# A routed-expert layer whose gather, one-hot turn and slot gates take float32r operands instead of bf16

## The chip, the cores and the metric

The kernel runs on one core of one Trainium2 chip. The metric is the device time of one execution in microseconds (us), the median of three runs; lower is better. TensorE does the matrix products, VectorE, ScalarE and GpSimd the elementwise work, and SyncE issues most transfers. In the profile they are PE (matmuls), PEld (TensorE's loads of the stationary operand), DVE, ACT, POOL and SP.

## The reference

Three residual blocks on x of 4 x 128 tokens with 128 features: a causal cross-attention with two heads, a self-attention over the 4 positions with 16 heads, and a feed-forward layer of 8 experts in which each of the 512 tokens goes to two experts with a weight each.

```python
x = x + _L0_xattn_ref(_layernorm(x), ctx_1024, ctx_1024, Wq, Wk, Wv, Wp, bp)
x = x + _L0_attn_ref(_layernorm(x), w_tor, b_tor, in_proj_w, in_proj_b, out_w, out_b)
# the expert layer, of the normalised x
order = jnp.argsort(flat_idx)
tok = order // top_k
xs = xf[tok]
h = jax.nn.gelu(jax.lax.ragged_dot(xs, w1, tokens_per_expert), approximate=False)
ys = jax.lax.ragged_dot(h, w2, tokens_per_expert)
ys = ys * flat_w[order][:, None]
out = jnp.zeros_like(xf).at[tok].add(ys)
```

## The kernel before, in words

Tokens lie as t = 0 to 3 groups of 128 (one group for each position, one token for each partition). Every engine has its own program, written out by hand in the order in which it runs; the engines meet only at semaphores. No scheduler moves anything.

**The one-hot.** Each expert has 144 slots, so there are 1152 slots: 8 chunks of 128 (one for each expert) and a ninth chunk with the 16 overflow slots of all experts. `take[:, t, slot]` is 1 where token p of group t holds that slot. DVE makes it for each t in two comparisons (function `slots_taken`): 1024 columns at line 536 and 128 columns at line 540. Both are placed between other work: t = 0 during the cross-attention, t = 1 to 3 between the norm and the products of the self-attention.

**The turn (L895, L395).** For the way back, PE turns each of the 9 chunks by a product with an identity: for chunk k four products (one for each t), `take` chunk stationary, `ident_b` moving, into one of two PSUM banks in alternation; ACT copies each full bank (512 columns) to `takeT` at line 395. Before turn k, PE waits until ACT has emptied the bank used by turn k-2. ACT does turns 0 to 5, then the two exponentials of the self-attention (L412), then turns 6 to 8. PE does turns 0 to 5, then the slot gates, then turns 6 to 8. Behind each turn but number 5 stands one product that nobody reads, `keep_warm` (L794, 512 bf16 columns); behind the last stand three.

**The slot gates (L930).** POOL splits each token's gates (L298 to L310) into three bf16 parts. PE multiplies each chunk of `take` with them: 36 products with `take` stationary, 32 of them with 3 moving columns and 4 with 24. DVE sums the parts at L683, L711 and L721.

**The self-attention's end.** PE sums the weighted values (`summed(q)`, L955), which DVE (L665, L671) and POOL make; ACT copies each result to oT (L419), PE multiplies by the output weights (`through_out_w`, L962), and DVE adds the residual (L691).

**The third norm and the gather (L976).** For each t, DVE takes statistics (L565), mean and variance (L569), adds epsilon (L573); POOL raises to -0.5 (L345); DVE applies it (L577). The normalised rows are split into three bf16 parts: ACT rounds the first part (L423), DVE subtracts (L695), ACT rounds the second part (L425), DVE subtracts again for the third (L699). PE then gathers with the parts stationary and `take` moving: for each part and t three products, of 128, 512 and 512 columns, into three PSUM banks that add up over all 12 (t, part) pairs. The PSUM results are copied to xg (DVE L730 and L734, ACT L451), and the eight experts follow (L1006, L1017, L1027, L1035). After its fourth rstd POOL adds the last bias to x2 (L346).

All of the expert stage is as it stands in the listing and isn't touched.

Of the kernel before, what the change touches and what calls it, by code (L numbers as in the profile page):

```python
# [27 lines left out]
BF16 = mybir.dt.bfloat16  # L28


def perceiver_layer(nc, x, ctxT, w_cross, w_self, cols, in_bias, rows, exp_idx, exp_wt, w1, w2, out):
    S, B, D = x.shape
    XH, DK = 2, D // 2
    H, HD = 16, D // 16
    E, FF = w1.shape[1:]
# [5 lines left out]
    SLOTS = E * CAP  # L41
# [23 lines left out]
    TURN_BANK = [0, 7]  # L65
    GATE_BANK = 1

    GATHER_BANK = [0, 4, 5]
# [16 lines left out]
    with ExitStack() as ctx:  # L85
        def sb(name, shape, dt=F32):
            return ctx.enter_context(nc.sbuf_tensor(name, shape, dt))
# [92 lines left out]
        gate_r = sb("gate_r", [128, 2, S, E])  # L180
        shared = sb("shared", [128, 3, E])
# [16 lines left out]
        names = """x_in ctx_in ws_in route_in bias_in bqkv_zeroed rows_in most_done res_done out_done acc_done  # L198
        ident_zeroed ident_done ones_done ident_b_done half_done ones_b_done tri_done iota_done var_eps_done
        rstd_done idx_done mask_zeroed mask_done slot_done xbp_done tor_zeroed tor_done pick_done pickw_done  # L200
        gate_done gate_hi gate_rest gate_mid gate_rest2 gate3_done qkv_done qk_pool head4_done head2_done sc0_pool
        x1b_done expr_done pn_pool pv_pool pv2_pool x2b_done wc_in fold_ps fold_done kq_ps kq_done vp_ps vp_done
        score_done exp_done probT_ps probT_done wqkv_ps wqkv_done bqkv_ps bqkv_done turn_ps turn_done xnT_ps xnT_done
        qkv_ps scd_done expd_done oT_ps oT_done xn_done xn3_hi xn3_rest xn3_mid yT_ps hr_ps hr_done scatter_done
# [3 lines left out]
        x2_done xn3_lo slot_gate_done xg_done yT_done ys_ps ys_lo sum_ps""".split()  # L208
        s = {n: sem(n) for n in names}
# [35 lines left out]
        def _(pool):  # L245
# [8 lines left out]
            pool.wait_ge(s["ident_done"], 1)  # L254
            g.tensor_copy(ident_b[:], ident[:]).then_inc(s["ident_b_done"], 1)
            g.memset(half[:], -0.5).then_inc(s["half_done"], 1)
# [48 lines left out]
            pool.wait_ge(s["gate_rest"], 1)  # L305
            g.tensor_copy(gate3[:, :, 1], gate_r[:, 0]).then_inc(s["gate_mid"], 1)
            pool.wait_ge(s["gate_mid"], 1)
            g.tensor_tensor(gate_r[:, 1], gate_r[:, 0], gate3[:, :, 1], ALU.subtract).then_inc(s["gate_rest2"], 1)
            pool.wait_ge(s["gate_rest2"], 1)
            g.tensor_copy(gate3[:, :, 2], gate_r[:, 1]).then_inc(s["gate3_done"], 1)  # L310

# [38 lines left out]
        def _(act):  # L350
# [128 lines left out]
        def _(dve):  # L479
# [189 lines left out]
            def add_pairs(q):  # L669
# [12 lines left out]
            dve.wait_ge(s["gates_ps"], 1)  # L682
            v.tensor_tensor(shared[:], bank[GATE_BANK][:, 3 * E:6 * E].rearrange("p (g e) -> p g e", g=3),  # L683
                            owner[:].rearrange("p (o e) -> p o e", o=1).to_broadcast([128, 3, E]), ALU.mult)\
                .then_inc(s["gates_read"], 1)
# [6 lines left out]

            def split_rest(t):
                dve.wait_ge(s["xn3_hi"], t + 1)
                v.tensor_tensor(xn3_r[:, t], xn[2][:, t], xn3[:, t, 0], ALU.subtract).then_inc(s["xn3_rest"], 1)  # L695

            def split_low(t):
                dve.wait_ge(s["xn3_mid"], t + 1)
                v.tensor_tensor(xn3[:, t, 2], xn3_r[:, t], xn3[:, t, 1], ALU.subtract).then_inc(s["xn3_lo"], 1)  # L699

            for w in range(S + 3):
                if 0 < w <= S:
                    norm_mv(2, w - 1)
                if w < S and w != 1:
                    residual_2(w)
                if 0 < w <= S:
                    norm_eps(2, w - 1)
                if w == 1:
                    residual_2(1)
                if w == 0:  # L710
                    v.tensor_reduce(slot_gate[:, 0:E], bank[GATE_BANK][:, 0:3 * E].rearrange("p (k g) -> p k g", g=3), AX.X, ALU.add)\  # L711
                        .then_inc(s["gates_read"], 1)
                if 1 < w <= S + 1:
                    split_rest(w - 2)
                if w > 2:
                    split_low(w - 3)
# [70 lines left out]
        def _(pe):  # L787
# [96 lines left out]
            def chunk(t, k):  # L884

                return take[:, t, k * CHUNK:(k + 1) * CHUNK]

            def turn(k):

                if k > 1:  # L890
                    pe.wait_ge(s["turn_done"], k - 1)
                for t in range(S):
                    if k == 0:
                        pe.wait_ge(s["take_done"], 2 * (t + 1))
                    last = mm(bank[TURN_BANK[k % 2]][:, t * B:(t + 1) * B], chunk(t, k), ident_b[:], start=True, stop=True)  # L895
                last.then_inc(s["turn_ps"], 1)
# [26 lines left out]
            def slot_gates_by_chunk():  # L923

                pe.wait_ge(s["gate3_done"], 1)
                for n in range(SC):
                    for t in range(S):
                        cols, gates = ((slice(3 * n, 3 * n + 3), gate3[:, t, :, n]) if n < E else
                                       (slice(3 * E, 6 * E), gate3[:, t].rearrange("p g e -> p (g e)")))
# [5 lines left out]
            pe.wait_ge(s["ident_b_done"], 1)  # L935
            pe.wait_ge(s["xnT_done"], S)
# [36 lines left out]
            def gather(t, part):  # L973
                pe.wait_ge(s[("xn3_hi", "xn3_mid", "xn3_lo")[part]], t + 1)
                for n, lo, hi in ((0, MAIN, SLOTS), (1, 0, MAIN // 2), (2, MAIN // 2, MAIN)):
                    last = mm(bank[GATHER_BANK[n]][:, 0:hi - lo], xn3[:, t, part], take[:, t, lo:hi],  # L976
                              start=(t == 0 and part == 0), stop=(t == S - 1 and part == 2))
                    if t == S - 1 and part == 2:
                        last.then_inc(s["xg_ps"], 1)
# [149 lines left out]
```

## Time and profile before

| | us |
|---|---|
| median of 3 runs | 79.17 (79.15 to 80.37) |
| the profiled execution, its own time | 79.42 |
| its span, first to last instruction | 77.7 |
| around the span | 1.7 |
| mean granted TensorE clock | 0.974 of full |

Busy in the span: PE 64.8 us (83%), PEld 46.5, DVE 52.0 (67%), ACT 33.6, POOL 25.0. A share of busy time is a mean over stages with different limits, so each stage has to be read by itself. A row of the profile names the line of the kernel, the engine, the operation, output and input tiles, and shapes (partitions x elements). "x4" is a count. "Idle before" is the time that the engine stood still just before, with what ended it. A matmul's duration includes its way through the array, so successive matmuls overlap in the rows: what one costs in a stream is the distance between two starts. f32 matmuls stand as two rows of the trace each.

### The profile page before, as it was taken

To read this page: it belongs to the slowest core of one execution; us is meant where nothing else is said; L and a number is where in the kernel's file an instruction comes from. 1 tells how busy PE (TensorE), PEld (TensorE's weight loads), DVE (VectorE), ACT (ScalarE), POOL (GpSimd) and SP (SyncE) were. 2 spreads that over 40 slices of the span, in tenths; PEclk is the share of its full clock that TensorE was granted. 3 is DMA by queue.
4 is the path that set the end of the run, shared out by engine and by line. 5 is a ranking of instruction groups with operands and counts; after the bars stand their busy time and mean duration, and the time that the engine had idled before them with its cause. 6 is when DMAs were issued, how large, how long until landed. Compare 5 with 4: busy or idle time off the path is not lost.

```text
span 77.7 us, 1442 instructions
## 1 busy us (share of the span) xinstructions
PE 64.8 (83%) x479; PEld 46.5 (60%) x482; DVE 52.0 (67%) x177; ACT 33.6 (43%) x98; POOL 25.0 (32%) x61
## 2 busy tenths in 40 slices
PE   5998899999974299398989978979999999996800
PEld 1154687565530249266843336959999999995600
DVE  1154999999989999999889944035444444448630
ACT  3306368971532195731244276714624614613300
POOL 5408998234647993093143900000000000000000
PEclk9999999999999999957999999999999999999998
DMA  1998999994000000000000000000000000000022
GB/s 8 255 322 180 322 335 413 415 424 173 8 0 0 0 0 4 0 0 0 0 0 8 0 0 0 0 0 0 0 0 8 0 4 0 0 0 8 0 73 79
DMA packets 3628, 5.91 MB, mean 76 GB/s; under 512 B 673, under 2 KB 2338, under 8 KB 3618
## 3 DMA queue, kind: packets, MB, share of 16 engines
q1 hardware_dynamic: 3474, 5.52, 20.9%
q10 hardware_dynamic: 144, 0.26, 1.6%
q8 instruction: 6, 0.10, 0.5%
q14 instruction: 4, 0.03, 0.1%
HBM read 5.52 MB, written 0.26 MB: 74 GB/s over the span
## 4 chain that ended last, share of the span: by engine, by line
PE 39%; DVE 10%; ACT 3%; issue 3%; POOL 2%; POOLq 1%; DVEq 0%; ACTq 0%
PE bank L1006 11%; PE bank L1017 9%; PE bank L1035 7%; PE bank L955 4%; PE bank L1027 3%; DVE xn L577 2%; PE bank L976 2%; POOL rstd L345 2%; PE bank L794 2%; PE bank L962 1%; DVE yT L740 1%; DVE ys L744 1%; DVE x L691 1%; ACT ys L443 1%; DVE acc L772 1%
## 5 line engine op out<-in xcount | busy, mean ns | idle before, releaser
L1006 PE MATMUL bank<-xg,w_sb 128*128 128x144 f32 x64 | 9.4, 292 | 0.3 <-DVE xg L734 0.3
L1017 PE MATMUL bank<-hid,w_sb 128*128 128x144 f32 x64 | 9.2, 286 | 0.0
L1006 PEld LDWEIGHTS bank<-xg,w_sb 128*128 128x128 f32 x64 | 8.3, 191 | 0.7 <-issue 0.7
L1017 PEld LDWEIGHTS bank<-hid,w_sb 128*128 128x128 f32 x64 | 8.4, 191 | 0.0
L443 ACT ACTIVATE ys<-ys 128x128 bf16<-128x128 f32 x9 | 2.7, 309 | 12.6 <-DVE ys L744 12.6
L1035 PE MATMUL bank<-ys,takeT 128*128 128x128 bf16 x108 | 7.6, 219 | 0.1
L976 PE MATMUL bank<-take,xn 128*128 128x512 bf16 (+1 forms) x35 | 6.5, 326 | 0.8 <-ACT xn L423 0.5
L1035 PEld LDWEIGHTS bank<-ys,takeT 128*128 128x128 bf16 x108 | 6.6, 98 | 0.6 <-ACT ys L443 0.2
L895 PE MATMUL bank<-ident_b,take 128*128 128x128 bf16 x36 | 3.8, 226 | 3.8 <-DVE take L540 1.7
L436 ACT ACTIVATE hid<-bank 128x288 f32<-128x288 f32 x16 | 6.4, 398 | 0.6 <-PE bank L1006 0.4
L740 DVE COPY yT<-bank 128x144 f32<-128x144 f32 x8 | 3.3, 418 | 4.7 <-PE bank L1017 4.7
L395 ACT ACTIVATE takeT<-bank 128x512 bf16<-128x512 f32 x9 | 4.9, 592 | 2.6 <-PE bank L895 2.5
L895 PEld LDWEIGHTS bank<-ident_b,take 128*128 128x128 bf16 x36 | 2.3, 98 | 6.0 <-ACT takeT L395 2.6
L744 DVE TENSOR_SCALAR ys<-bank,slot_gate 128x128 f32<-128x128 f32 x9 | 3.1, 350 | 3.4 <-PE bank L1027 3.3
L976 PEld LDWEIGHTS bank<-take,xn 128*128 128x128 bf16 x36 | 2.4, 97 | 4.6 <-ACT xn L423 1.9
L536 DVE TENSOR_TENSOR take<-slot_no,code 128x1024 bf16<-128x1024 bf16 x4 | 4.9, 1214 | 0.0
L748 DVE TENSOR_TENSOR ysr<-ys 128x128 f32<-128x128 f32 x9 | 2.6, 292 | 3.0 <-ACT ys L443 3.0
L314 POOL TENSOR_TENSOR rstd<-var_eps,half 128x1 f32<-128x1 f32 x4 | 3.1, 786 | 4.3 <-DVE var_eps L573 4.3
L798 PE MATMUL bank<-const-float32-0.0 128*32 128x512 f32 (+1 forms) x6 | 3.8, 807 | 0.8 <-PEq L1122 0.8
L577 DVE TENSOR_SCALAR xn<-x,mv,rstd 128x128 f32<-128x128 f32 x8 | 3.8, 476 | 0.7 <-POOL rstd L314 0.3
L752 DVE TENSOR_TENSOR ys<-ysr,ys 128x128 bf16<-128x128 f32 x9 | 2.6, 291 | 2.4 <-ACT ys L447 2.3
L345 POOL TENSOR_TENSOR rstd<-var_eps,half 128x1 f32<-128x1 f32 x4 | 2.4, 608 | 5.4 <-DVE var_eps L573 5.4
(139 smaller groups left out, 137.2 us busy)
## 6 DMA issues: line engine op xcount, KB each, us to landing
w_sb<-in_w SPq DMA_DIRECT2D x8, 512.0 KB, 8.3
ws_sb<-in_w_self SPq DMA_DIRECT2D x1, 320.0 KB, 4.4
wc_sb<-in_w_cross ACTq DMA_DIRECT2D x1, 256.0 KB, 3.1
x_sb<-in_x SPq DMA_DIRECT2D x1, 256.0 KB, 3.9
ctx_sb<-in_ctxT SPq DMA_DIRECT2D x1, 256.0 KB, 4.2
out<-acc SPq DMA_DIRECT2D x2, 128.0 KB, 2.7
row_sb<-in_rows SPq DMA_DIRECT2D x1, 192.0 KB, 4.4
idx_sb<-in_exp_idx SPq DMA_DIRECT2D x1, 4.0 KB, 3.8
```

The lines of the kernel that those rows point to most:

```text
L345: g.tensor_tensor(rstd[2][:, t:t + 1], var_eps[2][:, t:t + 1], half[:, 0:1], ALU.pow).then_inc(s["rstd_done"], 1)
L395: a.activation(takeT[:, k], bank[TURN_BANK[k % 2]][:], ACT.Copy).then_inc(s["turn_done"], 1)
L436: a.activation(hidr[:, e % 2, 2 * c:2 * c + 2], bank[HR_BANK[e][c]][:, 0:2 * CAP].rearrange("p (c n) -> p c n", c=2), ACT.Gelu).then_inc(s ...
L536: v.tensor_tensor(take[:, t, 0:MAIN].rearrange("p (e n) -> p e n", e=E), slot_no[:].rearrange("p (o n) -> p o n", o=1).to_broadcast([128, ...
L577: v.tensor_scalar(xn[n][:, t], src[:, t], mv[n][:, t, 0:1], rstd[n][:, t:t + 1], ALU.subtract, ALU.mult).then_inc(s["xn_done"], 1)
L740: v.tensor_copy(yT[:, :, e], bank[YT_BANK][:, 0:CAP]).then_inc(s["yT_done"], 1)
L744: v.tensor_scalar(ys[:, k % 3], bank[YS_BANK[k]][:, 0:D], slot_gate[:, k:k + 1], None, ALU.mult).then_inc(s["ys_done"], 1)
L895: last = mm(bank[TURN_BANK[k % 2]][:, t * B:(t + 1) * B], chunk(t, k), ident_b[:], start=True, stop=True)
L976: last = mm(bank[GATHER_BANK[n]][:, 0:hi - lo], xn3[:, t, part], take[:, t, lo:hi], start=(t == 0 and part == 0), stop=(t == S - 1 and par ...
L1006: last = mm(bank[HR_BANK[e][c // 2]][:, c % 2 * CAP:(c % 2 + 1) * CAP], w1_sb[:, e, c * 128:(c + 1) * 128], xg[:, e], start=True, stop=True)
L1017: last = mm(bank[YT_BANK][:, 0:CAP], w2_sb[:, e, c], hidr[:, e % 2, c], start=(c == 0), stop=(c == FC - 1))
L1035: last = mm(bank[SUM_BANK[t]][:, 0:D], takeT[:, k, t * B:(t + 1) * B], ys3[:, k % 3, part], start=(k == 0 and part == 0), stop=(k == SC - ...
```

## The change

`take`, the identity used by the turn, and the split gates become float32r, a 4-byte type. The normalised rows are split into two float32r parts (ACT copies the first, DVE subtracts for the second) instead of three bf16 parts, and the gates into two. The gather then has 8 (t, part) pairs and not 12, the gate products have 2 or 16 moving columns and not 3 or 24, and POOL has three operations fewer. The turned one-hot `takeT`, the scatter and the experts keep their types.

```diff
-        ident_b = sb("ident_b", [128, 128], BF16)
+        ident_r = sb("ident_r", [128, 128], F32R)
-        take = sb("take", [128, S, SLOTS], BF16)
+        take = sb("take", [128, S, SLOTS], F32R)
-        gate3 = sb("gate3", [128, S, 3, E], BF16)
+        gate2 = sb("gate2", [128, S, 2, E], F32R)
-        xn3 = sb("xn3", [128, S, 3, D], BF16)
-        xn3_r = sb("xn3_r", [128, S, D])
+        xn2p = sb("xn2p", [128, S, 2, D], F32R)
...
-            g.tensor_copy(gate3[:, :, 0], gate[:]).then_inc(s["gate_hi"], 1)
+            g.tensor_copy(gate2[:, :, 0], gate[:]).then_inc(s["gate_hi"], 1)
             pool.wait_ge(s["gate_hi"], 1)
-            g.tensor_tensor(gate_r[:, 0], gate[:], gate3[:, :, 0], ALU.subtract).then_inc(s["gate_rest"], 1)
...
+            g.tensor_tensor(gate2[:, :, 1], gate[:], gate2[:, :, 0].bitcast(F32), ALU.subtract).then_inc(s["gate2_done"], 1)
...
-                a.activation(xn3[:, t, 0], xn[2][:, t], ACT.Copy).then_inc(s["xn3_hi"], 1)
-                act.wait_ge(s["xn3_rest"], t + 1)
-                a.activation(xn3[:, t, 1], xn3_r[:, t], ACT.Copy).then_inc(s["xn3_mid"], 1)
+                a.activation(xn2p[:, t, 0], xn[2][:, t], ACT.Copy).then_inc(s["xn2p_hi"], 1)
...
-                v.tensor_tensor(xn3_r[:, t], xn[2][:, t], xn3[:, t, 0], ALU.subtract).then_inc(s["xn3_rest"], 1)
-                v.tensor_tensor(xn3[:, t, 2], xn3_r[:, t], xn3[:, t, 1], ALU.subtract).then_inc(s["xn3_lo"], 1)
+                v.tensor_tensor(xn2p[:, t, 1], xn[2][:, t], xn2p[:, t, 0].bitcast(F32), ALU.subtract).then_inc(s["xn2p_lo"], 1)
...
-                    last = mm(bank[TURN_BANK[k % 2]][:, t * B:(t + 1) * B], chunk(t, k), ident_b[:], start=True, stop=True)
+                    last = mm(bank[TURN_BANK[k % 2]][:, t * B:(t + 1) * B], chunk(t, k), ident_r[:], start=True, stop=True)
...
             for w in range(S + 1):
-                if w:
-                    gather(w - 1, 1)
                 if w < S:
                     gather(w, 0)
                 if w:
-                    gather(w - 1, 2)
+                    gather(w - 1, 1)
```

On PE, at the start of the gather, the rows of before are these (`xn3_hi`, `xn3_mid` and `xn3_lo` are the semaphores of the three parts; a row of 128 columns and one of 2 x 512 are one (t, part) pair).

```order
L976 MATMUL bank<-take,xn 128x128 [waits xn3_hi,turn_done]
L976 MATMUL bank<-take,xn 128x512 x2
L976 MATMUL bank<-take,xn 128x128 [waits xn3_mid]
L976 MATMUL bank<-take,xn 128x512 x2
L976 MATMUL bank<-take,xn 128x128 [waits xn3_hi]
L976 MATMUL bank<-take,xn 128x512 x2
L976 MATMUL bank<-take,xn 128x128 [waits xn3_lo]
L976 MATMUL bank<-take,xn 128x512 x2
```

At the same place the changed kernel has these.

```order
L961 MATMUL bank<-take,xn2p 128x128 [waits xn2p_hi,turn_done]
L961 MATMUL bank<-take,xn2p 128x512 x2
L961 MATMUL bank<-take,xn2p 128x128 [waits xn2p_hi]
L961 MATMUL bank<-take,xn2p 128x512 x2
L961 MATMUL bank<-take,xn2p 128x128 [waits xn2p_lo]
L961 MATMUL bank<-take,xn2p 128x512 x2
```

The second part's pair (`xn3_mid`) is gone; the last part of t still stands behind the first part of t + 1, and behind the first part of t = 3 there are two pairs where there were three.

On DVE, in the round of the third norm that takes statistics for t = 3, before:

```order
L569 BN_AGGR mv<-stats 128x2
L691 TENSOR_TENSOR x<-bank,x1b 128x128
L573 TENSOR_SCALAR var_eps<-mv 128x1
L695 TENSOR_TENSOR xn_r<-xn 128x128
L699 TENSOR_TENSOR xn<-xn_r,xn 128x128
L565 BN_STATS stats<-x 128x6
L577 TENSOR_SCALAR xn<-x,mv,rstd 128x128
```

and in the changed kernel:

```order
L560 BN_AGGR mv<-stats 128x2
L682 TENSOR_TENSOR x<-bank,x1b 128x128
L564 TENSOR_SCALAR var_eps<-mv 128x1
L686 TENSOR_TENSOR xn2p<-xn,xn2p 128x128
L556 BN_STATS stats<-x 128x6
L568 TENSOR_SCALAR xn<-x,mv,rstd 128x128
```

One subtraction stands between the epsilon of one group and the application of the norm, where there were two. Turns, gates and keep-warm products keep their order and their number.

## Rows read from the trace of the kernel before

**Rows 1.** Chain of waits, turn stage to experts: start us, us, what.
```profile
33.09 1.28 PE bank L794 x3
34.37 1.90 PE bank L955 x8
...
36.30 0.28 ACT oT L419
...
37.12 1.16 PE bank L955 x8
...
38.73 0.30 DVE x L691
...
41.45 0.67 POOL rstd L345
...
45.12 1.75 PE bank L976 x10
...
46.89 0.29 DVE xg L730
```

**Rows 2.** Timeline: start, us, engine, line, what, [idle before <-releaser].
```profile
28.10 0.40 PE L895 MATMUL bank<-ident_b,take 128*128 128x128 bf16 x4
...
29.18 0.40 PE L895 MATMUL bank<-ident_b,take 128*128 128x128 bf16 x4
29.42 1.09 PE L930 MATMUL bank<-gate,take 128*128 128x3 bf16 x36
30.36 0.82 PE L895 MATMUL bank<-ident_b,take 128*128 128x128 bf16 x8
...
32.57 0.52 PE L895 MATMUL bank<-ident_b,take 128*128 128x128 bf16 x4 [1.17 <-ACT takeT L395]
...
36.66 0.75 DVE L671 TENSOR_TENSOR pv<-pv 128x256 f32<-128x256 f32 x2
```

**Rows 3.** Stretches: busy time by engine (instructions), then granted clock, DMA share, GB/s.
```profile
29.30:32.70 3.40, 2.18 (x53) 1.78 (x52) 3.13 (x12) 2.10 (x6) 0.59 (x1) 1.00 0.01 2
32.70:36.10 3.40, 3.40 (x15) 2.47 (x13) 3.37 (x7) 0.90 (x2) 2.37 (x3) 0.50 0.00 0
```

**Rows 4.** One line's instructions: ns min/median/max, first and last start.
```profile
L930 PEld LDWEIGHTS bank<-gate,take x36: 95/96/98, 29.4 to 30.3; 128*128 128x128 bf16 x36
L847 PEld LDWEIGHTS bank<-ident,prob x8: 138/142/143, 11.4 to 16.4; 128*128 128x128 f32 x8
L847 PE MATMUL bank<-ident,prob x8: 272/272/273, 11.6 to 16.5; 128*128 128x128 f32 x8
L857 PEld LDWEIGHTS bank<-vp_sb,probT x16: 186/191/192, 12.5 to 17.9; 128*128 128x128 f32 x16
L875 PEld LDWEIGHTS bank<-ws_sb,btor_sb x2: 79/80/82, 15.1 to 15.1; 128*1 128x1 f32 x2
L811 PE MATMUL bank<-ctx_sb,fold_sb x4: 592/592/667, 6.1 to 7.5; 128*128 128x512 f32 x4
```

**Rows 5.** Timeline again: two f32 transposes of 128 columns each.
```profile
11.64 0.38 PE L847 MATMUL bank<-ident,prob 128*128 128x128 f32 x2
```

**Rows 6.** Groups by form: shapes xcount | busy us, mean ns | idle before.
```profile
L976 PE MATMUL bank<-take,xn 128*128 128x512 bf16 x23 | 6.2, 379 | 0.1
```

**Rows 7.** The one-hot's comparisons on DVE, one line's instructions, and a like f32 group.
```profile
L536 DVE TENSOR_TENSOR take<-slot_no,code x4: 1210/1211/1225, 12.1 to 24.5; 128x1024 bf16<-128x1024 bf16 x4
L540 DVE TENSOR_TENSOR take<-over_no,code x4: 219/500/1008, 13.2 to 25.6; 128x128 bf16<-128x128 bf16 x4
L583 DVE TENSOR_TENSOR qk<-qkv 128x128 f32<-128x128 f32 x1 | 0.3, 277 | 0.0
```

**Rows 8.** Timeline at the fourth group of the third norm.
```profile
43.37 1.26 POOL L346 TENSOR_TENSOR x2b<-x,row_sb 128x512 f32<-128x512 f32 x1
...
43.44 1.28 DVE L577 TENSOR_SCALAR xn<-x,mv,rstd 128x128 f32<-128x128 f32 x1
...
45.12 2.16 PE L976 MATMUL bank<-take,xn 128*128 128x128 bf16 x12 [0.52 <-ACT xn L423]
```

More of the change, by code:

```diff
@@ L28 @@
 BF16 = mybir.dt.bfloat16
+F32R = mybir.dt.float32r
 def perceiver_layer(nc, x, ctxT, w_cross, w_self, cols, in_bias, rows, exp_idx, exp_wt, w1, w2, out):
@@ L174, in perceiver_layer @@
         over_no = sb("over_no", [128, CAP - CHUNK, E], BF16)
[L175 removed]
+        take = sb("take", [128, S, SLOTS], F32R)
         takeT = sb("takeT", [128, SC, S * B], BF16)
         owner = sb("owner", [128, E])
[L179 to L181 removed]
+        gate2 = sb("gate2", [128, S, 2, E], F32R)
+        shared = sb("shared", [128, 2, E])
         slot_gate = sb("slot_gate", [128, SC])
[L183 to L184 removed]
+        xn2p = sb("xn2p", [128, S, 2, D], F32R)
         xg = sb("xg", [128, E, CAP])
@@ L207, in perceiver_layer @@
         x1_done qk_done sc0_done sc_done scm_done exps_done pn_done pv_done pv2_done gates_ps gates_read so_ps
-        x2_done xn3_lo slot_gate_done xg_done yT_done ys_ps ys_lo sum_ps""".split()
+        x2_done xn2p_lo slot_gate_done xg_done yT_done ys_ps ys_lo sum_ps""".split()
         s = {n: sem(n) for n in names}
@@ L254, in _ @@
             pool.wait_ge(s["ident_done"], 1)
-            g.tensor_copy(ident_b[:], ident[:]).then_inc(s["ident_b_done"], 1)
+            g.tensor_copy(ident_r[:], ident[:]).then_inc(s["ident_r_done"], 1)
             g.memset(half[:], -0.5).then_inc(s["half_done"], 1)
@@ L682, in _ @@
             dve.wait_ge(s["gates_ps"], 1)
-            v.tensor_tensor(shared[:], bank[GATE_BANK][:, 3 * E:6 * E].rearrange("p (g e) -> p g e", g=3),
-                            owner[:].rearrange("p (o e) -> p o e", o=1).to_broadcast([128, 3, E]), ALU.mult)\
+            v.tensor_tensor(shared[:], bank[GATE_BANK][:, 2 * E:4 * E].rearrange("p (g e) -> p g e", g=2),
+                            owner[:].rearrange("p (o e) -> p o e", o=1).to_broadcast([128, 2, E]), ALU.mult)\
                 .then_inc(s["gates_read"], 1)
@@ L691, in residual_2 @@
                 v.tensor_tensor(x2[:, t], bank[SO_BANK[t]][:, 0:D], x1b[:, t], ALU.add).then_inc(s["x2_done"], 1)
-            def split_rest(t):
-                dve.wait_ge(s["xn3_hi"], t + 1)
-                v.tensor_tensor(xn3_r[:, t], xn[2][:, t], xn3[:, t, 0], ALU.subtract).then_inc(s["xn3_rest"], 1)
             def split_low(t):
-                dve.wait_ge(s["xn3_mid"], t + 1)
-                v.tensor_tensor(xn3[:, t, 2], xn3_r[:, t], xn3[:, t, 1], ALU.subtract).then_inc(s["xn3_lo"], 1)
-            for w in range(S + 3):
+                dve.wait_ge(s["xn2p_hi"], t + 1)
+                v.tensor_tensor(xn2p[:, t, 1], xn[2][:, t], xn2p[:, t, 0].bitcast(F32), ALU.subtract).then_inc(s["xn2p_lo"], 1)
+            for w in range(S + 2):
                 if 0 < w <= S:
@@ L710, in _ @@
                 if w == 0:
-                    v.tensor_reduce(slot_gate[:, 0:E], bank[GATE_BANK][:, 0:3 * E].rearrange("p (k g) -> p k g", g=3), AX.X, ALU.add)\
+                    v.tensor_reduce(slot_gate[:, 0:E], bank[GATE_BANK][:, 0:2 * E].rearrange("p (k g) -> p k g", g=2), AX.X, ALU.add)\
                         .then_inc(s["gates_read"], 1)
[L713 to L716, printed above, removed]
+                if w > 1:
+                    split_low(w - 2)
                 if w < S:
@@ L923, in slot_gates_by_chunk @@
             def slot_gates_by_chunk():
-                pe.wait_ge(s["gate3_done"], 1)
+                pe.wait_ge(s["gate2_done"], 1)
                 for n in range(SC):
                     for t in range(S):
-                        cols, gates = ((slice(3 * n, 3 * n + 3), gate3[:, t, :, n]) if n < E else
-                                       (slice(3 * E, 6 * E), gate3[:, t].rearrange("p g e -> p (g e)")))
+                        cols, gates = ((slice(2 * n, 2 * n + 2), gate2[:, t, :, n]) if n < E else
+                                       (slice(2 * E, 4 * E), gate2[:, t].rearrange("p g e -> p (g e)")))
                         last = mm(bank[GATE_BANK][:, cols], chunk(t, n), gates, start=(t == 0), stop=(t == S - 1))
@@ L934, in _ @@
             pe.wait_ge(s["warm_done"], 1)
-            pe.wait_ge(s["ident_b_done"], 1)
+            pe.wait_ge(s["ident_r_done"], 1)
             pe.wait_ge(s["xnT_done"], S)
@@ L973, in gather @@
             def gather(t, part):
-                pe.wait_ge(s[("xn3_hi", "xn3_mid", "xn3_lo")[part]], t + 1)
+                pe.wait_ge(s[("xn2p_hi", "xn2p_lo")[part]], t + 1)
                 for n, lo, hi in ((0, MAIN, SLOTS), (1, 0, MAIN // 2), (2, MAIN // 2, MAIN)):
-                    last = mm(bank[GATHER_BANK[n]][:, 0:hi - lo], xn3[:, t, part], take[:, t, lo:hi],
-                              start=(t == 0 and part == 0), stop=(t == S - 1 and part == 2))
-                    if t == S - 1 and part == 2:
+                    last = mm(bank[GATHER_BANK[n]][:, 0:hi - lo], xn2p[:, t, part], take[:, t, lo:hi],
+                              start=(t == 0 and part == 0), stop=(t == S - 1 and part == 1))
+                    if t == S - 1 and part == 1:
                         last.then_inc(s["xg_ps"], 1)
```

12 lines of the change are left out of this document (3 added, 9 removed).

## The prediction

> **What bounds the kernel now.** I read the chain of waits first, since only what lies on it moves the end. Three pieces of it touch the change. In the turn stage PE is on it from 33.09: keep-warm products, then the sums of the weighted values, then the output weights [rows 1]. From 38.73 to 45.12 the third norm goes round DVE and POOL group by group. From 45.12 to 46.87 it is PE's gather, ten of its products, and behind the first copy at 46.89 the experts follow, which the change doesn't touch. So the end moves by as much as that copy moves.
>
> The timeline of the turn stage shows what sets the pace there [rows 2]: turns start at 28.10 and, two turns later, at 29.18, which is 0.54 apart, while PE has only four turning products and one keep-warm product to do in that time. ACT's copies pace it and PE has room. The 36 gate products take 0.94 us (29.42 to 30.36), then PE stands still for 1.17 us before the last turn, since ACT does its exponentials first. The stretches show the granted clock at 1.00 up to 32.7 and at 0.50, the 1.2 GHz level, from 32.7 to 36.1, right behind that idle time [rows 3].
>
> **Prices of a product.** A bf16 product of 512 columns takes 379 ns [rows 6]; the keep-warm products and those of the gather are of this form. An f32 one of 512 columns takes 592 ns for each of its two rows, one of 128 columns 272 ns [rows 4]: 320 ns for 384 columns, 0.83 ns a column. The same 166 ns of way through the array taken off (272 less 128 x 0.83), bf16 is 213 ns for 512 columns, 0.42 a column, or 53 ns for 128. A plain f32 product thus costs four times a bf16 one: two rows at half pace.
>
> No row shows float32r. The nearest are the f32 transposes, which read 4-byte operands too and stand as one row: two of them take 0.38 us together [rows 5], 272 ns each [rows 4], so their starts are 0.11 apart, 0.83 ns a column. The stationary load has its own price. With one column it takes 80 ns, a transpose's 142, an f32 product's 191, bf16's 96 [rows 4]. Above the one-column load that is 62 ns for a 4-byte load of 128 columns by the transpose and 111 by the f32 product (107 in a stream of f32 products, 128 x 0.83), and at most 26 ns in bf16, since the gate products, a load each, run 26 ns apart (0.94 us over 36) [rows 2].
>
> Turns are 128 columns wide: I take 107 ns, between 53 (as bf16) and 214 (as plain f32). Gate products are all load: I take 62 to 107 ns, between 26 and 214 (two loads of 107). The gather moves 512 columns: I take the bf16 pace, 0.42 ns a column, because the transposes' load brings in 128 4-byte columns in 62 ns, 0.48 a column, so operands of that size can be read at nearly that pace. That is a choice, since the load is not the moving side. Its other ends are 0.83 (the transpose) and 1.67 (plain f32).
>
> The Trainium skill bears on both. "TensorE: Matmul & The Clock Gate", section "LDWEIGHTS (loading the stationary operand)", prices a load at its columns over 1.2 GHz, and its section on weight-path modes gives the fast load to 128 columns of any type but FP32. By it, if float32r counts as FP32, a gate product is 107 ns, an estimate from that page, and the turn stage loses the 0.65 us worked out below. The trace agrees for bf16 and plain f32, but the transposes' load of 142 ns is shorter than that rule makes it. "FP8 and Floating Point Precision", section "TensorE Precision Notes", has true FP32 in four passes and a reduced-precision FP32 that is read as 4 bytes and cut; one pass of it would be the bf16 pace I took for the gather. No row here shows it.
>
> **The change, step by step.**
>
> *Gather.* Behind the arrival of the last first part (45.12) PE does pairs for two earlier arrivals and the last ones: four pairs of 1152 columns before, three after. Before, the first bank is complete after three pairs and the small product of the fourth; after, after two. A pair is 1152 x 0.42 = 0.48 us, or 0.53 if the 128-column product costs 107. So 3 x 0.48 + 0.05 becomes 2 x 0.48 + 0.05 or 2 x 0.53 + 0.11: gain 0.48 to 0.32, I take **-0.4**. The low part is ready in time: behind 45.12 it is one subtraction, some 0.28 us as an f32 operation of that size [rows 7], and PE reaches it after 46.
>
> *Norm.* The second subtraction (DVE) and the second copy (ACT) of each group go. The chain runs through POOL's power (41.45, 0.67 us) [rows 1]; DVE's subtractions stand beside it, so this gives **0**. Were that cover gone, 0.28 us for each of two groups would count. The fourth group's application is long, 1.28 us, beside POOL's addition of 1.26 us that began at 43.37 [rows 8], and in the new order it still is.
>
> *One-hot.* The large comparison takes 1211 ns for 1024 columns; an f32 operation of 128 takes 277 [rows 7], so the 896 columns between them cost 1.04 ns each: it runs at the f32 pace already, and 4-byte output should not change it. The small one takes 219 ns at least where f32 takes 277: 0.06 each, 0.24 for four if nothing hides it. Its longest (1008) waits for something else than its own columns. DVE is on the way to the sums, so I take **+0.1**, between 0 and 0.24.
>
> *Gates on POOL.* Three small operations fewer. PE's gate products at 29.42 show no idle time before them [rows 2], so nobody waited for the gates: 0.
>
> *Turn stage.* PE's share of a turn goes from 4 x 0.053 + 0.213 = 0.43 us to 4 x 0.107 + 0.213 = 0.64, above ACT's pace of 0.54. Over the five turns before the gates that is 0.5 us: gates begin at 29.9 and not 29.42. They take 36 x 0.062 = 2.2 or 36 x 0.107 = 3.85: to 32.1 or 33.8. The 1.17 us of idle are eaten, since ACT will have emptied its banks. Then three turns and five keep-warm products, 3 x 0.43 + 5 x 0.213 = 2.35: the sums can start at 34.5 or at 36.1.
> When would they have to? The second group's sum started at 37.12, right behind DVE's first pair addition (36.66 and half of 0.75: 37.04) [rows 1, 2]. Ahead of it come the first sum (8 x 0.107 = 0.86), the way through the array 0.17, ACT's oT 0.28, two hops of under 0.05, and the issue of the output weights 0.21: 1.6 us. So a start up to 35.5 costs nothing, and one at 36.1 costs 0.65 us, which everything behind it takes over: PE's second sum, the residual of the second group (38.73) and the norm. With the turns as taken this is 0 to 0.65 us; I take **+0.3**.
>
> Sum, against the profiled execution's 79.42 us: 79.42 - 0.4 + 0 + 0.1 + 0.3 = 79.4. That execution is 0.25 above the median of 79.17. I put the time at **79.4**, its own range 78.9 to 80.1.
>
> **Rivals.**
>
> *The clock stays low (slower).* Before, the clock fell at 32.7, behind a stretch in which PE had narrow products and then nothing [rows 2, 3]. After, it has up to 3.85 us of products with 2 columns there. Against: PE does not stand still. Should the clock be at half from 32.7 to 36.1, work that is left doubles: with the gates at 107 ns, 26 are done by 32.7; the other 10 take 2.1 us, one turn 0.86 and a keep-warm 0.43, which is 36.1; the rest at full clock takes 2 x 0.43 + 4 x 0.213 = 1.7. The sums start at 37.8, 2.3 us late; a second such stretch makes it 4. That gives 79.1 + 2.3 to 79.1 + 4, 81.4 to 83.1. With gates of 62 ns the sums start at 36.2, 0.7 late. It decides when the sums start after 37.2 (35.5 and 1.7 us). Chance 0.22.
>
> *Small products at the plain f32 price (slower).* Turns of 214 ns take 0.86 + 0.21 = 1.07 each, 0.53 above ACT's pace, and put the gates at 32.1; gates of 107 end at 35.9 and the sums start 3 x 0.86 + 1.07 later, at 39.6, 4.1 us late: 83.2. With gates of 214 it is 8 us late: 87. For it: plain f32 does this at 128 columns. Against: transposes of the same width don't. Chance 0.14.
>
> *The gather at two cycles a column.* A pair is then 0.96 us. The first five from 40.1 take until 45.3, with one short wait, so the backlog is 0.15 us, and the last copy waits for 2 x 0.96 + 0.11 and not for 3 x 0.48 + 0.05: 0.54 more. 79.42 + 0.15 + 0.5 + 0.4 = 80.4. Chance 0.10. (At the plain f32 pace eight pairs take 15.4 us where 6.8 lie between 40.1 and 46.9, some 8 us more.)
>
> *DVE gets in ahead of POOL (faster).* Were the norm's fourth application to start before POOL's addition, it would take about 0.3 us and not 1.28: 78.4. It decides at 43.37, and DVE was only there at 43.44, behind the same power of POOL's that frees the addition [rows 8]. Chance 0.04.
>
> **Numbers.** The hidden case has 0.48 and 0.02 is left for anything else, the plain f32 gather among it. About 2% is what a measurement of this kernel can tell from no change, so under 77.6 (79.17 less 1.6) is faster and over 80.8 slower. Faster would need several gains together: 0.03. Slower holds the clock and f32 cases, a part of the gather's, and the rest: 0.42. The range runs from 78.5 (both gains and nothing lost, a little more) to 83.3 and leaves out the dearest f32 prices.
>
> **What would show it.** Starts of the turning products 107 ns apart (53 or 214 refute it); 36 gate products in 2.2 to 3.85 us; gather rows of 512 columns at 379 ns (592 would be the slow pace); the granted clock between 32 and 40 us; the first sum's start against 35.5; from the fourth first part to the first xg copy 1.35 us in place of 1.77. I am wrong first of all if a gate product costs more than 107 ns, or if the clock falls in the middle of them and stays.

## The result and the profile after

| | before | after |
|---|---|---|
| median, us | 79.32 (79.15 to 80.37) | 90.27 (89.11 to 90.88) |
| profiled execution, its own time | 79.42 | 90.63 |
| its span | 77.7 | 88.9 |
| mean granted TensorE clock | 0.974 | 0.885 |

The ratio is 1.130 with an interval of 1.122 to 1.137: 13% slower, and far above the range that was given. Here and below, medians are of all executions of a kernel, while a ratio leaves out those more than 1.5% above its fastest, so that it can lie up to 1% beside the ratio of the medians. All four executions of the changed kernel had a mean granted clock of 0.881 to 0.897.

The page of the changed kernel has these slice rows for PE and for the granted clock (40 slices of 2.2 us, in tenths). At 5 the clock is at its 1.2 GHz level.

```profile
PE   6958999998726999999998979688899999997910
...
PEclk9999999999996555555557999999999999999999
```

The stretches of the trace (busy us by engine, then the granted clock) from the end of the one-hot to the sums show PE working without a gap, at half clock:

```profile
27.40:33.70 6.30, 6.25 (x26) 5.80 (x27) 5.42 (x14) 2.98 (x5) 1.96 (x3) 0.50 0.00 0
33.70:41.20 7.50, 7.50 (x38) 7.50 (x37) 5.51 (x11) 0.99 (x3) 2.37 (x3) 0.50 0.00 0
41.20:46.00 4.80, 4.80 (x20) 3.98 (x20) 0.17 (x1) 1.79 (x3) 0.00 (x0) 0.50 0.00 0
...
48.00:58.00 10.00, 8.12 (x43) 6.01 (x44) 6.31 (x27) 3.54 (x9) 3.68 (x5) 1.00 0.01 2
```

Before, the clock was at half for 3.4 us [rows 3]; now it is from 27.4 to 47.9, 20.5 us, and it falls at the end of PE's wait for the last one-hot, ahead of nearly all the turns, not behind the gates. The chain of waits (start us, us, what) now runs through turns and gates; before, it ran through DVE and ACT in that stage and reached PE only at 32.57, with the last turn [rows 2]:

```profile
24.84 1.96 DVE take L527
26.80 0.61 DVE take L531
27.45 0.47 PE bank L880
27.92 0.45 PE bank L779
28.38 0.75 PE bank L880 x4
...
33.92 7.59 PE bank L915 x36
41.51 0.95 PE bank L880 x4
...
46.16 1.72 PE bank L940 x8
...
54.78 1.31 DVE xn L568
...
56.48 1.49 PE bank L961 x7
57.99 0.29 DVE xg L715
```

L880 is the turn, L915 the gates, L779 the keep-warm product, L940 the sums, L961 the gather. The first xg copy went from 46.89 to 57.99, 11.10 us, and the span grew by 11.2. Three stations split it (before, then after):

- last product of turn 0, which waits for the last one-hot comparison: 26.69, 27.45: **+0.76**, of it 0.13 because the first comparison began later;
- from there to the first sum: 34.16 less 26.69 is 7.47, 45.96 less 27.45 is 18.51: **+11.04**;
- from the first sum to the copy: 12.73, 12.03: **-0.70**. The gather's last stretch gave 0.26 of it; most of the rest is that DVE's additions had long been done when the sums came.

PE stands still nowhere in the 18.51 us, and all of it is at half clock. This estimate splits it. At full clock the same work would take half, 9.3, or a little more, since turns at full clock take 0.67 and not 0.60 us with their keep-warm product (a later run): 5 x 0.07 more, 9.6. So about 2 us of the 11.04 is what the wider operands cost in themselves, and about 9 us is the clock.

The instructions by source line in the trace after show the load (PEld) that sets the price of a narrow product; the numbers are shortest, median and longest in ns, and the last row is the gather's group of 512 columns alone (count, busy us, mean ns, idle before):

```profile
L915 PEld LDWEIGHTS bank<-gate,take x36: 333/333/333, 33.6 to 41.1; 128*128 128x128 f32 x36
L880 PEld LDWEIGHTS bank<-ident_r,take x36: 186/333/353, 24.9 to 44.3; 128*128 128x128 f32 x36
L961 PEld LDWEIGHTS bank<-take,xn2p x24: 186/189/192, 51.4 to 57.8; 128*128 128x128 f32 x24
L961 PE MATMUL bank<-take,xn2p x24: 220/394/453, 51.4 to 58.1; 128*128 128x512 f32 x16, 128*128 128x128 f32 x8
L961 PE MATMUL bank<-take,xn2p 128*128 128x512 f32 x16 | 5.0, 421 | 0.0
```

A load takes 186 to 192 ns at full clock, which is plain f32's 191 and not the transposes' 142 [rows 4]. There is one row for each product, where plain f32 has two. The 36 gate products take 7.59 us, 211 ns each at half clock, where each took 26 ns before [rows 2]. The gather's rows of 512 columns have a mean of 421 ns against bf16's 379 [rows 6]: nearer to bf16's than to plain f32's 592 for each of two rows [rows 4]. (The median of 394 mixes both widths.)

### The profile page after: what moved, and what is told of

The parts are those of the page before. It is cut to its first block, busy times and chain, and to the rows that moved or that the text cites. A ratio compares the mean times of both kernels' runs of the same rounds, so it can differ in the third digit from the quotient of the medians.

```text
span 88.9 us, 1410 instructions
## 1 busy us (share of the span) xinstructions
PE 75.6 (85%) x470; PEld 60.6 (68%) x470; DVE 52.5 (59%) x173; ACT 32.9 (37%) x94; POOL 23.7 (27%) x58
## 4 chain that ended last, share of the span: by engine, by line
PE 57%; DVE 22%; POOL 5%; DMA 5%; issue 4%; ACT 3%; POOLq 1%; DVEq 0%; ACTq 0%
PE bank L989 9%; PE bank L915 9%; PE bank L1000 8%; PE bank L880 7%; PE bank L1018 7%; PE bank L779 5%; DMA x_sb<-in_x 5%; DVE take L527 3%; DVE xn L568 3%; PE bank L940 3%; PE bank L1010 2%; PE bank L825 2%; PE bank L961 2%; POOL rstd L307 2%; DVE stats L556 2%
## 5 line engine op out<-in xcount | busy, mean ns | idle before, releaser
L880 PE MATMUL bank<-ident_r,take 128*128 128x128 f32 x36 | 10.5, 456 | 2.8 <-DVE take L531 2.0
L880 PEld LDWEIGHTS bank<-ident_r,take 128*128 128x128 f32 x36 | 9.4, 324 | 4.2 <-DVE take L531 2.2
L388 ACT ACTIVATE takeT<-bank 128x512 bf16<-128x512 f32 x9 | 5.4, 597 | 15.1 <-PE bank L880 15.1
L915 PEld LDWEIGHTS bank<-gate,take 128*128 128x128 f32 x36 | 7.8, 333 | 0.0
L915 PE MATMUL bank<-gate,take 128*128 128x2 f32 (+1 forms) x36 | 7.8, 352 | 0.0
L961 PE MATMUL bank<-take,xn2p 128*128 128x512 f32 (+1 forms) x24 | 5.6, 371 | 1.5 <-ACT xn2p L416 1.4
L779 PE MATMUL bank<-warm 128*128 128x512 bf16 x10 | 6.1, 647 | 0.0
L961 PEld LDWEIGHTS bank<-take,xn2p 128*128 128x128 f32 x24 | 3.6, 189 | 3.3 <-ACT xn2p L416 2.7
L527 DVE TENSOR_TENSOR take<-slot_no,code 128x1024 fp32r<-128x1024 bf16 x4 | 5.7, 1422 | 0.0
L682 DVE TENSOR_TENSOR x<-bank,x1b 128x128 f32<-128x128 f32 x4 | 1.1, 276 | 7.2 <-PE bank L947 7.2
```

The costliest lines, as they stand in the source:

```text
L388: a.activation(takeT[:, k], bank[TURN_BANK[k % 2]][:], ACT.Copy).then_inc(s["turn_done"], 1)
L527: v.tensor_tensor(take[:, t, 0:MAIN].rearrange("p (e n) -> p e n", e=E), slot_no[:].rearrange("p (o n) -> p o n", o=1).to_broadcast([128, ...
L779: mm(bank[WARM_BANK][:], warm[:, 0:128], warm[:], start=True, stop=True)
L961: last = mm(bank[GATHER_BANK[n]][:, 0:hi - lo], xn2p[:, t, part], take[:, t, lo:hi], start=(t == 0 and part == 0), stop=(t == S - 1 and pa ...
```

## The experiments

All medians stand against runs of the kernel before on the same chip: 79.41 us for the first four kernels, 79.21 for the next four, 79.24 for the last four. The profiled executions differ in when the first one-hot comparison begins (12.0 to 13.7 us); where two traces are compared below, their times are counted from there.

Two theories stood at the start: **clock** (narrow 4-byte products leave the granted clock at half, and that is most of the loss) and **price** (a float32r product simply costs more, and that is most of it). A third part was open: what the one-hot's 4 bytes do on DVE.

### Back to bf16 for turn and gates, float32r gather kept

The upper two bytes of a 4-byte 0 or 1 are a bf16 0 or 1, so turn and gates can read the stored float32r one-hot as bf16, in steps of two.

```diff
+            def chunk_b(t, k):
+                return take[:, t, k * CHUNK:(k + 1) * CHUNK].bitcast(BF16).rearrange("p (n two) -> p n two", two=2)[:, :, 1]
-        last = mm(..., chunk(t, k), ident_r[:], ...)      # turn
+        last = mm(..., chunk_b(t, k), ident_b[:], ...)
-        last = mm(..., chunk(t, n), gates, ...)           # gates, gate2
+        last = mm(..., chunk_b(t, n), gates, ...)         # gate3 in bf16
```

> Gather in two float32r parts as changed; the turn and the slot gates read the upper halves of the same 4-byte one-hot as bf16 (every second element), with the bf16 identity and three bf16 gate parts of before. Theory (price and clock of the float32r turns and gates, 107 ns a product at full clock, 211 at half): gates back to 26 ns a product, first sum not after 35, 79.1 us (78.7 to 79.7), faster than before by the gather's 0.26 at most. Rival (DVE's 4-byte one-hot and its turns at the port shared with POOL carry the loss): stays above 80.5 us.

Measured 80.98 (80.58 to 81.84), ratio 1.019 (1.011 to 1.027). So 9.3 of the 11 us are gone and lie in turn and gates together. But it is not below before, as was expected: 1.6 us are left, where the gather should have given something back. Its profiled execution was at half clock twice, for 3.4 us from 29.2 and again from 39.4. Its timeline shows the large comparison of the last group (L534 here) behind a POOL product:

```profile
24.96 1.00 POOL L318 TENSOR_TENSOR qk<-qkv 128x384 f32<-128x384 f32 x1 [0.37 <-ACT qkv L406]
25.00 2.04 DVE L534 TENSOR_TENSOR take<-slot_no,code 128x1024 fp32r<-128x1024 bf16 x1
```

### Only the gates, only the turn, back to bf16

`turn_f32r` has only the gates' half of the edit above, `gates_f32r` only the turn's.

> Changed kernel with only the slot gates back in bf16 (three parts, upper halves of the one-hot); turns stay float32r. Theory that the gates' narrow products keep the clock at half: granted clock back at full soon after 31, five turns at a pace of 0.64 us, gates 0.94 us, first sum by 35: 79.3 us (79.0 to 80.2). Rival, the wait for the one-hot ahead of the turns is what fells the clock and turns alone hold it low: 81 to 83 us.

> Changed kernel with only the turn back in bf16; gates stay float32r with 2 parts. Theory that the gates' narrow products keep the clock at half: 36 products at 211 ns, 7.6 us, first sum at 39 to 42, 84 to 87 us, most of the 11 us. Rival, price alone at full clock: 36 at 107 ns, 3.85 us, first sum at 35.5 to 36, 79.3 to 80 us.

Gates back, turn in float32r: 83.07 (80.90 to 84.64), where the execution at a mean clock of 0.991 took 80.9 and those at 0.914 to 0.934 took 83.0 to 84.6. So the theory that only the gates hold the clock low missed (79.3 was expected), and one and the same kernel is 2.1 to 3.7 us slower in the executions with the lower clock. Turn back, gates in float32r: 84.49 (84.13 to 85.18), ratio 1.064 (1.056 to 1.071), at 0.933 to 0.938. Above the 80.98 with both back that is 2.1 and 3.5 us, together 5.6 of the 9.3 between 80.98 and 90.27. The parts don't add up: together they cost 3.7 us more than one by one. With a fixed price for each product only the cover makes such a difference, the time that the sums can start late at no cost; each part alone could use it, and it is 1.3 us (34.2 to 35.5). A clock that stays low longer can do the rest. The stretch of the kernel with the float32r turn, then three stretches and the gates' load of the other:

```profile
29.70:39.90 10.20, 10.20 (x73) 8.94 (x73) 9.00 (x22) 4.30 (x9) 2.38 (x4) 0.50 0.00 0
```

```profile
27.90:31.30 3.40, 3.13 (x19) 2.25 (x21) 3.40 (x8) 2.25 (x4) 1.96 (x3) 0.50 0.00 0
31.30:34.70 3.40, 3.40 (x35) 3.32 (x33) 3.13 (x12) 1.73 (x5) 0.00 (x0) 1.00 0.00 0
34.70:41.60 6.90, 6.68 (x35) 5.71 (x36) 4.49 (x9) 1.79 (x3) 2.37 (x3) 0.51 0.00 0
L919 PEld LDWEIGHTS bank<-gate,take x36: 190/192/333, 31.8 to 36.5; 128*128 128x128 f32 x36
```

With bf16 turns the clock was lost too, at 27.9, but it was back at 31.3, ahead of the gates; it fell again at 34.7, inside the float32r gates. With float32r turns it stayed at half for 10.2 us, through the bf16 gates.

### Filler products that hold the clock

`keep_warm(1)` is one bf16 product of 512 columns that nobody reads, 213 ns of PE's time at full clock. Against the changed kernel, with nothing taken out:

```diff
+                        if t == S - 1:
+                            keep_warm(8)        # turn 0, ahead of the wait for the last one-hot
                         pe.wait_ge(s["take_done"], 2 * (t + 1))
...
                     for t in range(S):          # gates
                         ...
+                    keep_warm(1)                # behind each four gate products
```

> Changed kernel with more PE work: 8 bf16 products of 512 columns in the wait for the last one-hot, and one after every four gate products (9). Clock theory: granted clock stays at full from 25 to 45, gate products 107 ns apart, gates with their fillers 5.8 us, first sum at 39: 82.8 us (82 to 84) in spite of 3.6 us of added work. Rival, float32r products cost 0.2 us each whatever the clock: 91 us or more.

Measured 83.48 (82.73 to 87.32), ratio 1.048 (1.037 to 1.058): **17 products more, and 6.8 us faster than the changed kernel**. The executions at 82.73, 83.47 and 83.48 had a mean clock of 0.999 to 1.000. The profiled one, at 87.32, lost the clock half way through the gates, and shows both levels in the same code:

```profile
27.70:31.40 3.70, 3.67 (x28) 3.34 (x29) 3.70 (x8) 2.99 (x5) 1.94 (x3) 1.00 0.00 0
31.40:34.70 3.30, 3.30 (x30) 3.17 (x30) 2.99 (x13) 1.11 (x3) 0.13 (x1) 1.00 0.00 0
34.70:38.50 3.80, 3.80 (x19) 3.45 (x17) 3.80 (x5) 0.00 (x0) 2.25 (x3) 0.50 0.00 0
```

```profile
32.62 0.34 PE bank L917 x4
32.96 0.26 PE bank L779
...
36.27 0.65 PE bank L917 x4
36.92 0.47 PE bank L779
```

(stretches, then the chain; L917 is the gates.) Four gate products and a filler take 0.60 us at full clock, 0.17 more than 4 x 0.107, and 1.12 at half. The turns at the start of the same chain, still at full clock, begin 0.63 and 0.72 apart in alternation: the 0.67 used above. In the full-clock executions the loss against before is 3.3 to 4.1 us. An estimate from the terms gives 3.6: wider products 2.0, nine fillers among the gates 9 x 0.17 = 1.5, one-hot 0.76, less 0.70. It gives 2.8 if the first eight products of the sums, which took 1.72 us at half clock in the trace behind the 0.70, take 0.86; none of the full-clock executions was profiled. The measured loss, with more products than the changed kernel has, settles price against clock.

Each place alone:

> Changed kernel with the 8 filler products in the wait for the last one-hot only, none between the gate products. If the wait alone fells the clock: full clock through turns and gates, 81.3 us (81 to 82.5). If the gates do it by themselves: full clock through the first turns, half from inside the gates on, 86 to 89.

> Changed kernel with the 9 fillers between gate products only, none in the wait for the one-hot. The clock falls near 27 as in the changed kernel and comes back inside the gates, after one or two stretches of 3.4 us: 84 to 87 us. If gates with fillers still keep it low: 91 to 93.

Fillers in the wait alone: 86.43 (85.49 to 87.11), mean clock 0.938 to 0.939. As expected if the gates lose the clock by themselves (86 to 89), five turns ran at full clock, and it fell inside the 36 gate products (5.90 us). Fillers among the gates alone: 92.05 (91.44 to 92.63), ratio 1.158 (1.151 to 1.166), which is 1.8 us above the changed kernel and where 84 to 87 was expected of the clock theory. The clock had fallen at 30.2, before the gates began at 33.7, and the fillers did not bring it back:

```profile
28.70:33.90 5.20, 5.20 (x26) 4.84 (x28) 5.10 (x14) 2.98 (x5) 1.90 (x3) 0.65 0.00 0
33.90:44.10 10.20, 10.20 (x47) 9.39 (x47) 5.95 (x14) 0.99 (x3) 2.38 (x3) 0.50 0.00 0
```

So both places are needed, and even then only three executions of five kept the clock; a wide product behind each four narrow ones can keep it but did not restore it. Why it did not is open.

### The one-hot in 4 bytes alone

The kernel before, with `take` declared float32r and every reader (turn, gates, gather) on the upper halves as bf16. PE's work is as before.

```diff
-        take = sb("take", [128, S, SLOTS], BF16)
+        take = sb("take", [128, S, SLOTS], F32R)
```

> The kernel before with only the one-hot stored as float32r; turn, gates and gather read its upper halves as bf16, all else as before. Theory (DVE's small comparison gets 60 ns longer, so POOL's product for the fourth group reaches the shared port first and DVE's large comparison takes 2034 ns instead of 1210, some 1.0 us on DVE's way to the sums): 80.4 us (80.0 to 81.2), large comparison of the fourth group near 2034 ns. Rival (the 1.6 us of the previous mixed kernel came from the clock or the gather): 79.3 to 79.6, comparison at 1210.

Measured 81.32 (80.03 to 82.03), ratio 1.018 (1.007 to 1.029). The two kernels' groups for the large comparison, the changed type first and the kernel before behind it (count, busy us, mean ns, idle before):

```profile
L537 DVE TENSOR_TENSOR take<-slot_no,code 128x1024 fp32r<-128x1024 bf16 x4 | 5.7, 1421 | 0.0
```

```profile
L536 DVE TENSOR_TENSOR take<-slot_no,code 128x1024 bf16<-128x1024 bf16 x4 | 4.9, 1214 | 0.0
```

Three of the four are as they were; the last takes 2.03 us. DVE's weighting of the values starts 1.04 us later and the first xg copy 1.12 later, counted from the first comparison. The clock was at 1.00 all through the turn stage of this execution. So the one-hot in 4 bytes makes 1.1 of the hybrid's 1.6 us. It is two meetings with POOL, not one. The last two comparisons together take 0.5 us more, since in the kernel before the small one had waited for POOL (1.01 us). The rest comes behind them, at DVE's product of 512 columns: before, it began 0.06 us ahead of POOL's addition x1b; with the one-hot in 4 bytes, here and in the changed kernel, it comes behind that addition and takes 1.46 us. The rows of before, then those of the changed kernel:

```profile
28.08 0.67 DVE L583 TENSOR_TENSOR qk<-qkv 128x512 f32<-128x512 f32 x1
28.14 1.74 POOL L328 TENSOR_TENSOR x1b<-x,row_sb 128x512 f32<-128x512 f32 x1
```

```profile
28.17 1.27 POOL L321 TENSOR_TENSOR x1b<-x,row_sb 128x512 f32<-128x512 f32 x1
...
28.53 1.46 DVE L574 TENSOR_TENSOR qk<-qkv 128x512 f32<-128x512 f32 x1
```

### The order at the port

"Port" is only a name here for what the rows show: of a DVE and a POOL operation that meet, the later one waits for the other. If the 2.03 us come from POOL's product getting in 0.04 us ahead, holding that product back should bring 1.21 again.

```diff
                 if t == S - 1:
+                    pool.wait_ge(s["take_done"], 2 * S)     # POOL, ahead of its last qk product
```

> Float32r gather with bf16 turn and gates, and POOL starts its product for the fourth group only after DVE's last comparison. Theory (order at the port): comparison back at 1210 ns, 79.2 us (78.7 to 79.8), 1 to 1.5 us under the version without the wait. Rival (the order at the port doesn't matter, 4-byte writes do): 80.6 to 81.

> Control: the kernel before with the same wait on POOL. DVE already came first there, by 0.02 us, and its last small comparison (1008 ns) then waited for POOL: with the wait 0.22 to 0.28 us, so DVE may gain up to 0.7 us on the way to the sums: 78.6 to 79.4. If the order at the port gives nothing: 79.4.

In the hybrid the comparison is back at 1.21 us, and POOL comes behind it:

```profile
26.04 1.21 DVE L536 TENSOR_TENSOR take<-slot_no,code 128x1024 fp32r<-128x1024 bf16 x1
...
27.18 0.28 DVE L540 TENSOR_TENSOR take<-over_no,code 128x128 fp32r<-128x128 bf16 x1
...
27.60 1.38 POOL L320 TENSOR_TENSOR qk<-qkv 128x384 f32<-128x384 f32 x1 [1.96 <-DVE take L540]
```

Counted from the first comparison, the weighting starts 0.15 us after that of before (1.11 without the wait) and the first xg copy 0.08 ahead. The wait moves POOL's addition x1b behind DVE's product as well, so it ends both meetings. The median moved less than the trace: 80.59 (79.72 to 81.25), ratio 1.011 (1.004 to 1.018), where 79.2 was expected and the hybrid had 1.019 (1.011 to 1.027). The place is shown by the trace; the intervals overlap, so the gain in time is not. The control, the same wait in the kernel before, gives 79.50, ratio 1.000 (0.995 to 1.006), where 78.6 to 79.4 was expected. There DVE was ahead of POOL anyway (24.49 against 24.51). The last small comparison does come down, from 1.01 to 0.21 us, but POOL's addition x1b, now later, meets another DVE operation (L636, 1.12 us), and the weighting starts 21.02 us after the first comparison, where before had 21.05:

```profile
25.87 0.21 DVE L542 TENSOR_TENSOR take<-over_no,code 128x128 bf16<-128x128 bf16 x1
...
29.62 1.12 DVE L636 SCALAR_TENSOR_TENSOR sc<-sc,tor 128x128 f32<-128x128 f32 x1
```

### The norm's fourth application

The fourth application takes 1.28 us beside POOL's addition [rows 8]. Held back, the addition should leave 0.34.

```diff
+            pool.wait_ge(s["xn_done"], 3 * S)       # POOL, ahead of the last bias
```

> The kernel before; POOL adds the last bias to x2 only after DVE has applied the norm to the fourth group. That application then takes 0.35 us, not 1.28, and the first xg copy comes 0.9 us earlier: 78.3 us (78.0 to 78.7). If the chain runs elsewhere there: 79.2.

> Float32r gather in two parts, bf16 turn and gates from the upper halves, POOL's fourth product behind the comparisons, last bias behind the norm. Theory: fourth application 0.35 us; the gather is two arrivals behind, 0.26 us less than with three parts, against 0.15 us more on DVE: 78.2 us (77.9 to 78.7), within 0.3 of the kernel before with the same late bias. If the two-part gather is worth more where the norm's last round is short: 77.8.

In the kernel before: 79.38, ratio 1.001 (0.997 to 1.004), where 78.3 was expected. The timeline shows why nothing came:

```profile
43.70 0.34 DVE L578 TENSOR_SCALAR xn<-x,mv,rstd 128x128 f32<-128x128 f32 x1
...
44.12 1.26 POOL L347 TENSOR_TENSOR x2b<-x,row_sb 128x512 f32<-128x512 f32 x1 [0.46 <-DVE xn L578]
44.42 1.11 DVE L696 TENSOR_TENSOR xn_r<-xn 128x128 f32<-128x128 f32 x1 [0.38 <-ACT xn L424]
```

The application is short, and the addition now blocks the subtraction behind it, for which the second part waits. With two parts only the low one waits for it. The hybrid with both waits has 78.99 (78.60 to 80.59), ratio 0.996 (0.992 to 0.999). In its trace the first xg copy comes 1.03 us earlier than before, counted from the first comparison, as expected; the median did not follow to the expected 78.2 (77.9 to 78.7), and why is open.

### The best version

The last kernel plus four fillers ahead of the wait for the last one-hot, and four more than before where PE stands still for ACT's exponentials.

```diff
+                        if t == S - 1:
+                            keep_warm(4)
                         pe.wait_ge(s["take_done"], 2 * (t + 1))
...
+                elif k == TURNS + 1:
+                    keep_warm(5)
```

> The two-part version with late bias, and more filler products: 4 in the wait for the last one-hot and 4 more behind the eighth turn. Theory: clock at full throughout, but the sums wait for DVE's values, so the gain is under 0.2 us: 78.1 (77.8 to 78.7). Rival, the stretch at half clock under the sums costs 0.5 us or more there: 77.6.

Measured 78.51 (78.01 to 80.00), ratio 0.989 (0.983 to 0.994), the lowest median of all, 1.1% below the kernel before and within what was expected. The kernel before did not get the same fillers, so how much of this belongs to the float32r gather is not shown. The clock stays full through the turn stage, where before had its 3.4 us at half [rows 3]:

```profile
27.00:34.00 7.00, 5.63 (x76) 3.38 (x77) 6.69 (x18) 4.62 (x10) 4.02 (x7) 1.00 0.00 1
```

## Why the prediction was wrong

**The turn stage, +0.3, is the step that failed.** Its prices were at the right end. A turn with its keep-warm product takes 0.67 us at full clock (0.64 taken), and gate products start 0.11 apart, the upper end of the 62 to 107 that was kept open. The lower end came from the transposes' load, and that was the wrong neighbour: the load of a float32r product is plain f32's (192 ns against 191), not the transpose's (142). The prediction's sentence on the Trainium skill had the right price: if float32r counts as FP32, a gate product is 107 ns, from "TensorE: Matmul & The Clock Gate", section "LDWEIGHTS (loading the stationary operand)". The trace agrees: at full clock gate products start 0.11 us apart. With 107 ns for both, the sum's own working had the sums at 36.1, 1.9 us later than before; the traces make it about 2.

What it took as given was full clock, at which the stage stays under ACT's and DVE's cover up to 35.5. The clock was at half from 27.4, so a turn with its keep-warm product took 1.20 us and not 0.64, the gates 7.6 and not 3.85, and the sums started at 45.96.

**The rival "The clock stays low" had the mechanism, with chance 0.22, and was mis-sized.** It let the clock fall where it had fallen before, at 32.7, for one or two stretches of 3.4 us: 2.3 to 4 us. In the trace it fell 5.3 us sooner, in the wait for the last one-hot, and stayed down for 20.5 us. It reckoned with a clock that comes back by itself while PE is busy; in this stream PE was never idle and it did not come back until 47.9. The argument against it, that PE does not stand still, did not hold: PE's 18.5 us without a gap were at half clock. The last line of the prediction named the case, a clock that falls and stays, yet gave it neither a price nor a place in the range. At half clock throughout, the plan's own numbers give 2 x (5 x 0.64 + 3.85 + 2.35) = 18.8 us behind turn 0, where 18.5 was measured: the price could have been worked out.

**The gather, -0.4: right sign, smaller.** The stretch from the fourth first part to the first copy went from 1.77 to 1.51 us, 0.26. The streamed pair starts 0.58 apart (0.48 to 0.53 taken), and the first behind a wait takes 0.68. The rival of two cycles a column, 0.96 us a pair, is refuted. (Its sum in the prediction, 79.42 + 0.15 + 0.5 + 0.4, is 80.5 and not 80.4.)

**The norm, 0: right.** The fourth application still takes 1.30 us beside POOL's addition, and the chain goes through POOL's power as before.

**The one-hot, +0.1: mis-sized, for a reason that lay outside it.** The small comparison takes 66 ns more (285 ns at least where it was 219), as reckoned. But the order at the last large comparison turned. The timeline before, where DVE is 0.02 us ahead and POOL's product takes 2.04 us:

```profile
24.49 1.21 DVE L536 TENSOR_TENSOR take<-slot_no,code 128x1024 bf16<-128x1024 bf16 x1
24.51 2.04 POOL L318 TENSOR_TENSOR qk<-qkv 128x384 f32<-128x384 f32 x1 [0.36 <-ACT qkv L406]
```

and after:

```profile
24.72 1.00 POOL L311 TENSOR_TENSOR qk<-qkv 128x384 f32<-128x384 f32 x1 [0.36 <-ACT qkv L399]
24.76 2.03 DVE L527 TENSOR_TENSOR take<-slot_no,code 128x1024 fp32r<-128x1024 bf16 x1
```

Now POOL is first by 0.04 us, its product takes 1.00, and DVE waits it out: 2.03 us in place of 1.21. With the second meeting that follows from it (DVE's product of 512 columns, 1.46 for 0.67), this is worth 1.1 us at the first xg copy where the clock holds (`take4_only`). The Trainium skill, "SBUF — State Buffer", section "Who interferes with whom", has a VectorE instruction with two SBUF inputs contend with GpSimd's reads, and whoever comes first blocks the other. The trace agrees: 2.03 against 1.21, and 1.11 against 0.29 for the subtraction. The prediction used such a collision for the norm and did not look for others at the comparisons, though 1008 ns for a comparison that takes 219 stood in its rows [rows 7].

**The gates on POOL, 0: right.** Nothing waited for them.

## What to carry to other kernels

At full clock a 4-byte stationary operand of 128 columns takes 107 ns in a stream where bf16 takes at most 26, so float32r pays where the moving side is wide (512 columns) and loses where it is narrow; a 4-byte one-hot can serve both, since narrow products can read its upper halves as bf16. Where a change makes PE's products narrow and load-bound, price the whole stage at half clock as well, not one stretch of it, and see whether it is still covered. Where a DVE operation gets even 60 ns longer, look for a POOL operation that starts within that time behind it.

## What the runs showed of the hardware that had not been expected

- PE's rows were gapless for 18.5 us (stretches above: 7.50 of 7.50 us busy, loads 7.50 of 7.50 too) with the granted clock at 0.50 throughout. A busy row is no evidence of a full clock.
- Seventeen unread products more made the kernel 6.8 us faster; nine of them in the wrong place alone made it 1.8 us slower.
- The load-bound products halve their pace with the clock too: the load's row goes from 192 to 333 ns, and starts from 0.11 to 0.21 us apart.
- Reading a 4-byte tile as bf16 in steps of two costs the load nothing. In the hybrid with the port wait the gates' loads are 96 ns, as before [rows 4]:

```profile
L928 PEld LDWEIGHTS bank<-gate,take x36: 96/96/98, 30.2 to 31.1; 128*128 128x128 bf16 x36
```

What stays open: what exactly in the stream of narrow products leaves the clock at half, and why the fillers among the gates keep it and do not restore it; and the 1.1% that the hybrid with the port wait lost by its ratio while its trace shows nothing lost up to the first xg copy.
